# Early scatters paced, TensorE filled in the gap before the leaves, and half of the second-layer weights written as zeros instead of loaded

### What does this kernel compute?

```python
x = x + tanh(g_xattn) * cross_attention(ctx, layernorm(x))      # 16 heads of 16, causal mask, softmax
n = layernorm(x)
for tree in "qkv":                                              # three fast-feedforward trees
    cur = 0
    for _ in range(4):                                          # 15 nodes, 16 leaves
        cur = 2 * cur + 1 + (n @ node_w[cur] + node_b[cur] >= 0)
    leaf = cur - 15
    y[tree] = relu(n @ w1[leaf] + b1[leaf]) @ w2[leaf] + b2[leaf]   # 256 -> 64 -> 256, one leaf for each token
x = x + tanh(g_ffn) * softmax(y.q @ y.k.T / 16) @ y.v
```

### What was edited?

Five edits, at the end of attention and in routing:

1. SP no longer issues L446. It issues the three loads of w2, and then for each tree waits for `w2_zero` and loads b2.
2. ScalarE, after its copy of `x2t`, writes rows 64 to 127 of each `W2[s]` from a block of zeros (`maskw`), four instructions of 64 x 1024 a tree; then `w2_zero` is raised, and row 64 gets its b2.
3. GpSimd waits for further semaphores before scatters 2, 4, 5, 6, 7, 8 and 10 of the first twelve: the end of the exponent scores, and then the steps of the last batch up to its node scores. The last four have no new wait.
4. TensorE runs 32 more matmuls without a reader: 10 after `pos_ready` 2, 8 after `pos_ready` 3, 8 after `leaf_ready`, 6 after the 16 scatters of tree 0, ahead of the first transposes of the leaves.
5. VectorE's `route` for tiles 0 to 11 is cut in two: tiles 0 to 7 go in 17 steps, one to a unit, into units 6 to 22 of the last batch; tiles 8 to 11 stay where all twelve were.

```diff
@@ -272,6 +272,7 @@
         zero_ready = sem("zero_ready")
         xs_zero = [sem(f"xs_zero{s}") for s in range(SETS)]
 
+        w2_zero = sem("w2_zero")
         w1_in = sem("w1_in")
         w2_in = [sem(f"w2_in{n}") for n in range(SETS)]
         sel_ready, rank_full, pos_ready, leaf_ready = (
@@ -443,9 +444,10 @@
                     sp.wait_ge(pv_done, TB * NG * B)
                 sp.dma_start(W2[s][0:HID, :].rearrange("p (l d) -> p l d", l=LEAVES),
                              trees[s][4].rearrange("l h d -> h l d")).then_inc(w2_in[s], 16)
-                sp.dma_start(W2[s][HID + 1:P, :].rearrange("p (l d) -> p l d", l=LEAVES),
-                             trees[s][4][:, 1:HID, :].rearrange("l h d -> h l d")).then_inc(w2_in[s], 16)
+            for s in range(SETS):
+                sp.wait_ge(w2_zero, s + 1)
                 sp.dma_start(W2[s][HID:HID + 1, :], trees[s][5].rearrange("(a l) d -> a (l d)", a=1)).then_inc(w2_in[s], 16)
+
             def load_rows(u):
 
                 k = len(slots(u))
@@ -568,7 +570,13 @@
 
             pool.wait_ge(xn_ready, XN2_TURN(B - 2))
             pool.wait_ge(pos_ready, 1)
+            paced = {2: (exp_full, NU * NG * B), 4: (d_free, turn["t", B - 1, NG - 1] + 1),
+                     5: (a_free, turn["aot", B - 1, 0] + 1), 6: (a_free, turn["o", B - 1, 0] + 1),
+                     7: (d_free, turn["o", B - 1, 1] + 1), 8: (d_free, turn["x2t", B - 1, 1] + 1),
+                     10: (d_free, turn["n", B - 1, 0] + 1)}
             for t in range(EARLY):
+                if t in paced:
+                    pool.wait_ge(*paced[t])
                 scatter(0, t)
             pool.wait_ge(xn_ready, XN2_TURN(B - 1))
             pool.wait_ge(pos_ready, 2)
@@ -729,6 +737,14 @@
             evac_pv(B - 1, NG - 1)
             evac_aot(B - 1)
             evac(("x2t", B - 1, 0), XT[:, 0, :], ps_a[:, :])
+            act.wait_ge(exp_full, NU * NG * B)
+            act.wait_ge(pv_done, TB * NG * B)
+            for s in range(SETS):
+                for n in range(4):
+                    last = nc.scalar.activation(
+                        W2[s][HID:P, 4 * D * n:4 * D * (n + 1)].rearrange("p (a c) -> p a c", c=D),
+                        maskw[HID:P, 0:D].unsqueeze(1).to_broadcast([P - HID, 4, D]), ACT.Copy)
+                last.then_inc(w2_zero, 1)
 
             act.wait_ge(leaf_ready, 1)
             def evac_y(n):
@@ -1058,8 +1074,15 @@
             nc.tensor.matmul(ps_exp[:, 1, 0:w], onesb[:, :], CUM[:, w * (T - 1):w * T], start=True,
                              stop=True).then_inc(rank_full, 1)
 
+            pe.wait_ge(pos_ready, 2)
+            hold(10)
+            pe.wait_ge(pos_ready, 3)
+            hold(8)
+            pe.wait_ge(leaf_ready, 1)
+            hold(8)
+            pe.wait_ge(xs_out[0], 16 * T)
+            hold(6)
             pe.wait_ge(w1_in, 48)
-            pe.wait_ge(leaf_ready, 1)
             def turn_y(n):
 
                 b, s = divmod(n, 2)
@@ -1106,7 +1129,7 @@
                 if 0 <= r < NP:
                     for s in range(SETS):
                         if SLOTS * s in slots(r):
-                            pe.wait_ge(w2_in[s], 48)
+                            pe.wait_ge(w2_in[s], 32)
                     pe.wait_ge(ht_free, r + 1)
                     if r >= 2:
                         pe.wait_ge(y_free, r - 1)
@@ -1427,7 +1450,7 @@
                     else:
                         ins = nc.vector.tensor_tensor(CUM[:, w * t:w * (t + 1)], CUM[:, w * (t - 1):w * t],
                                                       sel[:, w * t:w * (t + 1)], ALU.add)
-                    if t == last - 1:
+                    if t == last - 1 and last > T // 2:
                         ins.then_inc(sel_ready, 1)
                         if last < T:
                             dve.wait_ge(sel_ready, 1)
@@ -1575,9 +1598,11 @@
                         evac(("x2t", b - 1, 1), copy(XT[:, 1, :], ps_d[:, :]))
                     if b >= 2 and k == NODE_AT[b] + 2:
                         evac_scores(b - 1)
+                    if b == B - 1 and 6 <= k < 6 + ROUTE_STEPS + T // 2:
+                        route(0, T // 2, k - 6)
                     if b == B - 1 and k == NODE_AT[b] + 3:
-                        for step in range(ROUTE_STEPS + EARLY):
-                            route(0, EARLY, step)
+                        for step in range(ROUTE_STEPS + EARLY - T // 2):
+                            route(T // 2, EARLY, step)
                     if b == B - 1 and k == RANK_AT + 1:
                         early_places()
             normalise(B - 1, NG - 1)
```

### What does the profiler show before the change?

How to read it: one execution, slowest core, us unless ns; L and a number is a source line. 1 busy time by engine, 2 the same in 40 slices (tenths; PEclk the granted TensorE clock), 3 DMA queues, 4 the chain that set the end, 5 groups by cost and what they waited for, 6 DMA issues and landing times.

```text
span 551.4 us, 9451 instructions
## 1 busy us (share of the span) xinstructions
PE 447.4 (81%) x2883; PEld 278.3 (50%) x2883; DVE 327.2 (59%) x1005; ACT 216.7 (39%) x444; POOL 140.7 (26%) x167
## 2 busy tenths in 40 slices
PE   4868679889896898899788742188887899999998
PEld 3433325345543355445344431166676677766766
DVE  4877757786578855787675648523434334544432
ACT  3210235455343443355445400034555455443332
POOL 8510500500016000000000251642553343164400
PEclk9996989999999879999998985589999999999999
DMA  8753696229923097402500398748988888633211
GB/s 253 188 184 110 176 249 202 77 79 193 260 76 115 3 181 213 133 3 78 155 1 3 78 261 172 236 118 253 276 287 259 264 255 273 196 87 105 87 48 58
DMA packets 79368, 86.09 MB, mean 156 GB/s; under 512 B 6615, under 2 KB 74644, under 8 KB 79316
## 3 DMA queue, kind: packets, MB, share of 16 engines
q1 hardware_dynamic: 73239, 72.33, 47.6%
q0 software_dynamic: 5152, 12.95, 7.3%
q10 hardware_dynamic: 928, 0.20, 0.2%
HBM read 46.10 MB, written 39.06 MB: 154 GB/s over the span
## 4 chain that ended last, share of the span: by engine, by line
PE 59%; DVE 17%; issue 7%; SPq 6%; DMA 6%; ACT 2%; another core or an unknown queue 2%; ACTq 1%; DVEq 0%
PE ps_max L1101 5%; PE ps_exp L873 5%; PE ps_max L851 5%; PE ps_max L1130 4%; SPq L448 4%; PE ps_pv L890 4%; PE ps_a L1114 4%; PE ps_d L1114 4%; DMA QK<-MT 4%; DVE ps_max L1270 4%; PE ps_a L811 3%; PE ps_d L786 2%; PE ps_d L811 2%; PE ps_d L1152 2%; PE ps_a L1152 2%
## 5 line engine op out<-in xcount | busy, mean ns | idle before, releaser
L702 ACT ACTIVATE PT<-ps_exp 128x512 f32<-128x512 f32 (+1 forms) x176 | 94.3, 558 | 138.6 <-PE ps_exp L878 137.3
L1270 DVE CUSTOM_DVE_ANT_0 ps_max<-ps_max,maskw 128x384 f32<-128x384 f32 (+1 forms) x128 | 79.7, 634 | 41.3 <-PE ps_max L851 39.3
L565 POOL DMA_INDIRECT xs_dram<-XS,POSI x48 | 47.3, 986 | 188.0 <-issue 142.8
L851 PE MATMUL ps_max<-QK 96*128 96x128 bf16 (+3 forms) x256 | 67.7, 319 | 18.3 <-DVE MX L1270 11.1
L873 PE MATMUL ps_exp<-QK 99*128 99x512 bf16 (+3 forms) x256 | 66.4, 313 | 7.0 <-DMA QK<-MT 7.0
L890 PE MATMUL ps_pv<-PT,VA 128*32 128x128 f32 (+3 forms) x512 | 50.3, 469 | 0.0
L757 ACT ACTIVATE PT<-ps_max,B1T 64x128 f32<-64x128 f32 x93 | 33.7, 363 | 36.8 <-PE ps_max L1101 17.9
L873 PEld LDWEIGHTS ps_exp<-QK 99*128 99x128 bf16 x256 | 24.2, 101 | 45.6 <-ACT PT L702 17.0
L878 PE MATMUL ps_exp<-maskt,identb 128*128 128x128 bf16 (+2 forms) x176 | 44.3, 251 | 0.0
L851 PEld LDWEIGHTS ps_max<-QK 96*128 96x128 bf16 x256 | 22.4, 101 | 43.1 <-DVE MX L1270 19.4
L1273 DVE TENSOR_REDUCE MX<-ps_max 128x2 f32<-128x512 f32 (+1 forms) x48 | 32.3, 687 | 19.4 <-PE ps_max L855 19.3
(11 more groups left out here) (225 smaller groups left out, 821.9 us busy)
## 6 DMA issues: line engine op xcount, KB each, us to landing
xs_dram<-zeros SPq DMA_DIRECT2D x12, 992.0 KB, 8.1
Q<-xs_dram SPq DMA_DIRECT2D x45, 256.0 KB
ys_dram<-PARTS SPq DMA_DIRECT2D x45, 256.0 KB
QK<-parts_dram SPq DMA_DIRECT2D x36, 256.0 KB, 7.6
parts_dram<-PARTS SPq DMA_DIRECT2D x16, 384.0 KB, 2.6
QK<-parts_dram SPq DMA_DIRECT2D x24, 128.0 KB, 2.8
X<-in_x_dram SPq DMA_DIRECT2D x4, 512.0 KB, 8.3
out_dram<-X SPq DMA_DIRECT2D x16, 128.0 KB
```

The lines of the kernel that those rows point to most:

```text
L565: nc.gpsimd.indirect_dma_start(out=xs_dram[s][:, :], out_offset=bass.IndirectOffsetOnAxis(ap=POSI[:, c:c + 1], axis=0), in_=XS[:, t, :], i ...
L702: nc.scalar.activation(PT[:, grp % 2, heads[0]:heads[-1] + 1, START[j]:START[j] + w], ps_exp[:, k % EXP_BANKS, 0:w * len(heads)].rearrange ...
L851: last = nc.tensor.matmul(ps[:, a, :], q_of(b, HG * hg + h, ROWS, P * i, P * (i + 1)), k_of(b, HG * hg + h, ROWS, 0, w), start=(a == 0), s ...
L1270: nc.vector.tensor_tensor_reduce(scores, scores, maskw[:, S - w:S], 1.0, LOWEST, ALU.add, ALU.max, MX[:, b % 2, hg, i, heads[0]:heads[0] + ...
```

### What were the times without the change?

| | us |
|---|---|
| median of 3 runs (lowest to highest) | 554.95 (552.87 to 558.67) |
| the profiled execution, its time | 553.09 |
| its span in the trace | 551.4 |
| TensorE / VectorE / ScalarE / GpSimd busy | 447.4 / 327.2 / 216.7 / 140.7 |
| mean granted clock of TensorE | 0.941 of full speed |

### What was expected?

The bound was taken to be one chain in routing, from attention's end to the first page's matmul. 0.4 - 3.9 + 0.7 - 1.2 - 1.3 - 2.85 = -8.15 took 554.95 to 546.8 us; 80% range 543.3 to 555.0.

### What happened to the run time?

New time over old: 0.987, so faster.

| | us |
|---|---|
| before, median of 5 runs on the same chip (lowest to highest) | 552.87 (550.79 to 558.67) |
| changed, median of 5 runs (lowest to highest) | 545.07 (542.04 to 552.26) |
| ratio, 95% interval | 0.987 (0.9825 to 0.9915) |
| the same again on another occasion: 544.02 against 551.59, ratio | 0.9857 (0.9803 to 0.9911) |

The change makes the kernel 1.3 to 1.4% faster; 546.8 was predicted.

What follows compares the result with a forecast made beforehand.

Steps and rivals of the forecast that it cites:

- Late hand-over: After attention's last transposes: VectorE's 6.06 us idle, put down to the train of scatters, shrinks to 2.2; -3.9 us.
- second one: At the node scores: their hand-over to VectorE may come late from scatters 8 and 9, released just then; +0.7 us.
- Node scores at full clock: In routing: the node scores take 1.95 us instead of 3.62 and VectorE's wait of 1.20 goes; -1.2 us.
- The loads, 3 us sooner: On SP's queue: with 3 of 6 MB gone, the first rows' load goes out 3 us sooner; rows there at 352.7.
- Fillers: Ahead of the first page transposes: 14 fillers behind the list of leaves set TensorE's start, 354.4 against 355.69; -1.3 us.
- first transposes to first matmul: On TensorE at the first page: at full clock this stretch takes 4.4 us instead of 7.25; -2.85 us.
- Route steps: In attention's last batch: the wait of 1.28 us at the ranks goes, eight steps cost 1.7; net +0.4 us.
- Zeros: On ScalarE after attention: twelve zero writes, at most 14.4 us in all, end before the rows' load; 0 us.
- Rival A: After the last transposes: the hand-over stays late, giving nothing there or at the node scores; 551.2 us, chance 0.25.
- Rival B: The late hand-over stays and a second comes at the node scores from scatters 8 and 9; 557.3 us, chance 0.08.
- Rival C: Hand-over shortens, but the clock falls ahead of the list of leaves or never returns before it; 549.8 us, chance 0.17.
- forecast's own range: For the whole kernel: 543.5 to 549.5 us, from all of 6.1 gained and +2.2 in the route steps.

Runs made afterwards that it cites:

- no_pacing: The changed kernel without the new waits ahead of GpSimd's scatters, all else kept; ratio to the kernel before 0.998.
- pacing_alone: The kernel before with only the new waits ahead of scatters 2, 4 to 8 and 10 added; ratio to the kernel before 0.999.
- old_loads: The changed kernel with the load L446 of rows 65 to 127 back and without ScalarE's zeros; ratio to the kernel before 0.999.
- no_fillers: The changed kernel without the 32 new matmuls without a reader; ratio to the kernel before 0.984.
- small_scatters: The changed kernel without the new waits, scatters 0 to 11 writing 32 of each row's 256 numbers to another tensor; ratio to the kernel before 0.999.
- loads_alone: The kernel before with only L446 taken out and ScalarE's zeros in its place; ratio to the kernel before 0.994.
- fillers_ahead: The changed kernel with fillers only behind the second places (10) and third (26), none later or between first page transposes; ratio to the kernel before 0.975.

### Why was the prediction right, step by step?

The time was predicted at 546.8 against 554.95, -8.15 us; measured were -7.8 and -7.6. The steps, against the traces:

- **Late hand-over, -3.9** (and +0.7 for a second one). The cause was put down rightly: no_pacing against the changed kernel. The size was too small: VectorE's idle time of 6.06 went whole, nothing of the 2.2 was left at the copy, and no second hand-over appeared. About 1.3 us of delay stand one step earlier instead, where VectorE waits 2.29 us for the first half of the last projection instead of 0.96. From the projection to the places 6.2 us went, where -3.9, +0.7 and -1.2 make -4.4.
- **Node scores at full clock, -1.2.** 1.95 us and no wait; from the end of the wait for the copy to the places 12.73 became 11.58, -1.15.
- **The loads, 3 us sooner.** The load went out 8.1 us after the places instead of 10.8 (-2.65). Here is the step that was wrong in kind. The sum adds the hand-over's gain and the loads' gain as if each stood alone. pacing_alone and old_loads show that with the old loads the rows hand the first back: 7.4 us gained at the places, 5.8 lost at the rows. "Nothing of issue time is gained" was read from where the issue of the last load ended before, 344.53, 8 us ahead of the rows' load. In pacing_alone, too, it ends 2.9 us ahead (346.40 against 349.30), so the issue is not what holds the rows up. What the prediction left out is that moving the bytes takes until after that, with DMA at 0.91 in 335 to 340 before: places that come 7 us sooner find the loads still under way. So the removed loads were worth 8.7 us at the first transposes, not 3, but only once the pacing was in (19.8 us behind the places in pacing_alone, 11.1 in no_fillers; the split aside, these two differ in the loads alone). The total was right since the change has both.
- **Fillers, -1.3, and first transposes to first matmul, -2.85.** Measured -1.2 and -2.77. The clock returned within the first 18, and the 3.14 us ahead of the list of leaves did not bring it down here. In five of the eight profiled executions that had these groups the clock did fall (12.8 us to the transposes became 14.4 and more). What the prediction did not ask is what the same kernel does without the fillers: no_fillers is as fast by its ratio, since TensorE reaches the rows sooner there.
- **Route steps, +0.4.** The wait at the ranks went; the rest lies under the spread that the clock makes in the last batch, 53 to 58 us.
- **Zeros, 0.** 0.96 us each, over at 338.0, ahead of the rows' load by 8.7 us, with an idle ScalarE. Right.

Rival A is ruled out by the copy of `x2t` with no idle time. The rule of the Trainium skill behind it ("SBUF — State Buffer", section "SBUF: two separate sides") is not contradicted by that: small_scatters shows that the bytes are not what delays. But it does not forecast the delay either, which comes and goes with the train of scatters. No run here tests a port. Rival B did not occur: the two scatters behind the copy cost the node scores nothing. Rival C held in part: the clock did fall again in those five executions, for 3.4 to 6.8 us, but the last fillers brought it back, and -2.8 between transposes and matmul stayed in four of them. The sum of the trace's steps from the last projection to the first page's matmul is 46.6 before and 36.5 after, -10.2; 2.5 us of it is missing in the span, nearly all of it because this execution's last batch took 55.9 us and not 53.5, with slices at a lower clock in it. So that the forecast came within 0.6 us of both measurements is in part luck: these steps gained 1.6 us more than its terms for them (-8.55, all but the route steps), all of it at the hand-over, and in this trace a slower last batch took more than that away.

Two ends of the forecast's own range do not come out of what it names for them: all of 6.1 gained gives 544.6 and not 543.5, and +2.2 in the route steps gives 548.6 and not 549.5.

### What carries over to other kernels?

When a gain is read off one chain, look up when each other queue that feeds the same consumer would be done (here DMA at 0.91 of its time in the very stretch that was to become shorter), since an edit may be worth nothing until a second limit just below it is moved too, and each part alone then measures as little or nothing (0.6% and 0.1% here, 1.4% together). A train of indirect DMAs beside a hand-over between engines should be broken right at the hand-over; two waits did as much as seven. Fillers that hold the clock did best here in one unbroken group that ends where the engine's wait ends, with none of them behind it.

### What did the runs show of the hardware?

- A hand-over from TensorE to VectorE comes up to 6.7 us late under 12 back-to-back indirect DMAs of GpSimd (loads_alone: the copy starts 7.4 us after the transposes' end, 0.7 in the changed kernel), and no less late when these carry an eighth of the bytes. ScalarE is not released with it: its copy starts 4.0 us after that end before and 1.1 in no_pacing, where VectorE's starts 6.9 and 6.1 after it. Without the train, with loads and scatters in flight at a DMA share of 1.14 (325 to 330 in the changed kernel), VectorE starts within 0.7 us.
- After ten gathers in a row GpSimd itself is still released 2.26 us late, as before; nothing was paced there:

```profile
490.38 0.94 POOL L600 DMA_INDIRECT QK<-ys_dram,POSI  x1 [2.26 <-remote]
```

- With 3 MB more of `W2` to load, the reader of the first rows (256 KB) starts 7.9 us after their load's issue (pacing_alone) instead of 3.0 (no_fillers, 346.65 against the load at 343.68).
- The granted clock came back 5 us after TensorE's first filler here (338.65 to about 343.8) and 5.7 in fillers_ahead (337.75 to 343.5). In attention it fell for stretches of 3.4 or 6.8 us, in places that differ from one execution to the next, and the last batch went from 53.1 us (mean clock 1.00) to 58.0 (0.88) with it.
